# Attention of a gated cross-attention block as a software pipeline of tiles instead of pairs of tiles

**Profile.** How to read it: one execution, slowest core, us unless ns; L and a number is a source line. 1 busy time by engine, 2 the same in 40 slices (tenths; PEclk the granted TensorE clock), 3 DMA queues, 4 the chain that set the end, 5 groups by cost and what they waited for, 6 DMA issues and landing times.

```text
span 807.9 us, 15479 instructions
## 1 busy us (share of the span) xinstructions
PE 775.9 (96%) x5744; PEld 449.4 (56%) x5744; DVE 651.4 (81%) x1150; ACT 468.8 (58%) x751; POOL 300.7 (37%) x247
## 2 busy tenths in 40 slices
PE   4889999999999999989999999999999999999995
PEld 4577777777777777634444444444444444444442
DVE  6797878877888778859969879789699698876865
ACT  2468886666666664455655465476566554654751
POOL 2343338999999997212103003003021030302100
PEclk9979999999999999999999999999999999999998
DMA  8055552334243231000200201202102003011011
GB/s 302 1 209 158 165 170 60 102 103 129 55 128 104 52 78 27 2 1 6 40 7 27 79 1 47 60 0 71 33 16 81 7 19 84 0 52 52 1 39 66
DMA packets 76578, 53.21 MB, mean 66 GB/s; under 512 B 61696, under 2 KB 62208, under 8 KB 76544
## 3 DMA queue, kind: packets, MB, share of 16 engines
q1 hardware_dynamic: 76544, 52.78, 22.4%
HBM read 29.69 MB, written 8.39 MB: 47 GB/s over the span
## 4 chain that ended last, share of the span: by engine, by line
issue 49%; POOL 7%; DVE 0%; POOLq 0%
POOL xs L1171 6%; DVE t L1359 0%; POOL grs L1180 0%; POOLq L1121 0%; POOLq L1171 0%; DVE t L1383 0%; POOL g_rs L1164 0%; POOL t L1159 0%; POOLq L1182 0%; POOLq L1169 0%; POOL t L1154 0%; DVE gr L1363 0%; POOLq L1179 0%; POOL t L1157 0%; POOLq L623 0%
## 5 line engine op out<-in xcount | busy, mean ns | idle before, releaser
L1207 PE MATMUL R<-wt,gw 128*128 128x512 f16 x1024 | 236.7, 379 | 0.0
L1277 ACT ACTIVATE gf<-Z 128x512 f32<-128x512 f32 x128 | 75.6, 591 | 177.5 <-PE Z L1196 177.5
L1207 PEld LDWEIGHTS R<-wt,gw 128*128 128x128 f16 x1024 | 99.5, 98 | 119.5 <-issue 0.8
L1321 DVE SCALAR_TENSOR_TENSOR gw<-gf,wsc,gw 128x512 f16<-128x512 f32 x128 | 103.1, 806 | 51.2 <-ACT gw L1283 51.1
L1196 PE MATMUL Z<-g_xt,wt 128*128 128x512 f16 x512 | 117.9, 379 | 1.1 <-PEq L623 1.1
L1196 PE MATMUL Z<-g_xt_odd,wt 128*128 128x512 f16 x512 | 117.7, 379 | 0.0
L1180 POOL TENSOR_TENSOR grs<-ge,neg_half 128x4 f32<-128x4 f32 x8 | 8.1, 1015 | 238.4 <-DVE ge L1355 238.4
L219 PE MATMUL psum<-xt,wq 128*128 128x256 f16 x768 | 95.1, 275 | 1.7 <-DVE pr L1060 1.6
L1283 ACT ACTIVATE gw<-gf,wsc 128x512 f16<-128x512 f32 x128 | 92.4, 722 | 4.4
L789 PE MATMUL psum<-wo,ot 128*128 128x512 f16 x384 | 88.3, 379 | 4.3 <-DVE ot L981 4.3
L1196 PEld LDWEIGHTS Z<-g_xt,wt 128*128 128x128 f16 x512 | 49.9, 98 | 62.0 <-issue 2.0
(11 more groups left out here) (153 smaller groups left out, 1126.7 us busy)
## 6 DMA issues: line engine op xcount, KB each, us to landing
xs<-x SPq DMA_DIRECT2D x16, 512.0 KB, 5.4
wt<-w_ffn SPq DMA_DIRECT2D x8, 1024.0 KB, 5.9
wc<-w_ffn SPq DMA_DIRECT2D x16, 512.0 KB, 3.6
out<-ob SPq DMA_DIRECT2D x28, 256.0 KB, 2.2
wt<-wk_t SPq DMA_DIRECT2D x1, 1024.0 KB, 6.6
wt<-wq_t SPq DMA_DIRECT2D x1, 1024.0 KB, 8.9
wt<-wv_t SPq DMA_DIRECT2D x1, 1024.0 KB, 11.9
wt<-wo_t SPq DMA_DIRECT2D x1, 1024.0 KB, 13.5
```

Of the source, the lines that this page charges most:

```text
L1207: last = mm(R[tt][:, :], gw[:, a, h, tt * P:(tt + 1) * P], wpr[:, h, :], start=(h == 0 and a == 0), stop=(h == HB - 1 and a == 1))
L1277: a_.activation(gf[:, h % GR], Z[h % NZ][:, :], ACT.Gelu, scale=1.0 / X_SCALE).then_inc(gelu_done, 1)
L1321: v.scalar_tensor_tensor(gw[:, 1, h, :], gf[:, h % GR], wsc[:, h:h + 1], gw[:, 0, h, :], ALU.mult, ALU.subtract).then_inc(gw_ready, 1)
```

**Timings so far.**

- time, median of 3 (lowest to highest): 808.84 us (808.45 to 809.73)
- the profiled execution: its own time, its span: 809.43 us, 807.9 us
- PE busy of the span: 775.9 us, 96%
- DVE, ACT, POOL busy: 651.4, 468.8, 300.7 us
- PE busy in 150 to 190, 190 to 230, 230 to 270 us: 39.59 us of 40.00 in each
- DVE, ACT, POOL busy in 190 to 230 us: 32.22, 24.93, 38.21 us
- PE busy in 45 to 70, 70 to 90 us: 23.63 of 25.00, 18.98 of 20.00 us
- PE busy in 330 to 350 us: 15.80 of 20.00 us
- one pair in the steady stage, from project_o to project_o (196.62 to 215.26 us): 18.64 us
- high piece of q on ACT, low piece on DVE, each: 0.60, 0.69 us
- scores shifted on DVE (two maxima, two subtractions): 1.50 + 1.11 + 0.47 us

**Computes.**

```python
# x: (2, 2048, 512); ctx: (2, 77, 512); 16 heads of 32
def xattn(query, kv, w_q, w_k, w_v, w_o):
    q = (query @ w_q.T).reshape(B, T_q, 16, 32)
    k = (kv @ w_k.T).reshape(B, 77, 16, 32)
    v = (kv @ w_v.T).reshape(B, 77, 16, 32)
    attn = softmax(einsum('bqhd,bkhd->bhqk', q, k) * 32 ** -0.5, axis=-1)
    return einsum('bhqk,bkhd->bqhd', attn, v).reshape(B, T_q, 512) @ w_o.T

def ternary(W):                      # gamma = mean(|W|) + 1e-6
    Ws = W / gamma
    return sign(Ws) * minimum(round(abs(Ws)), 1.0)

def ffn(x, W_fc, ln_w, ln_b, W_proj):  # 512 -> 2048 -> 512
    h = gelu(x @ ternary(W_fc).T, approximate=False)
    return layernorm(h, ln_w, ln_b) @ ternary(W_proj).T

x = x + tanh(g_xattn[0]) * xattn(layernorm(x), ctx, w_q, w_k, w_v, w_o)
x = x + tanh(g_ffn[0]) * ffn(layernorm(x), W_fc, ln_w, ln_b, W_proj)
```

**Modification.** A turn now handles one tile (half a pair) instead of a pair. In the turn of tile n, PE makes the scores of n, the output projection of n-3, the transposed P of n-1, half of the q projection of the next pair, the transposed o of n-2, and the values of n-1, in this order. Each kind of product has its own PSUM banks: three for scores, T0 to T2 for P (two of them for values as well), Q and O. The transposed x and q are held twice, the second copy in the space of g_xt. Sums of absolute values are made one in each of the first eight turns, and the two thresholds come apart, at pairs 2 and 4, where each waits for its four sums; the chunks of ternary weights are spread from pair 2 to pair 14. On PE, ACT and DVE pairs 0 to 4 and 11 to 15 are written out, and six pairs run in a loop of two. Excerpts of the diff:

```diff
-xt = sb(att, "xt", [P, 2, DB, 2 * P], f16)
-q = sb(att, "q", [P, 2, DB, 2 * P], f16)
+lent = g_xt[:].rearrange("p a k n -> p (a k n)").rearrange("p (b a k n) -> p b a k n", b=2, a=2, k=DB)
+xts = (lent[:, 0], sb(att, "xt", [P, 2, DB, 2 * P], f16)[:])
+qs = (lent[:, 1], sb(att, "q", [P, 2, DB, 2 * P], f16)[:])
 axh = sb(att, "axh", [P, 2, 2, D], f16)
...
 sc_ps = psum[:, 0:3 * 512]
-X0, V1, T0, T1, V0 = (psum[:, 512 * n:512 * (n + 1)] for n in range(3, 8))
+T0, T1, T2, Q, O = (psum[:, 512 * n:512 * (n + 1)] for n in range(3, 8))
...
-    CHUNKS = (0, 0, 0, 0, 2, 1, 2, 1, 2, 1, 2, 1, 2, 1, 1, 0)
+    CHUNKS = (0, 0, 1, 1, 1, 2, 1, 1, 1, 2, 1, 1, 1, 2, 1, 0)
...
-    class Banks:
-        P_ = ((T0, T1, X0), (X0, V1, T1))
-        V_ = ((T0, T1), (X0, V1))
-        V_BOTH = (both(5), both(3))
-        OT = (T0, X0)
-        O = (T0, V0)
-    class LastBanks(Banks):
-        SC = psum[:, 3 * 512:6 * 512]
-        P_ = (tuple(sc_ps[:, 512 * n:512 * (n + 1)] for n in range(3)), (T0, T1, V0))
-        V_ = ((X0, V1), (T0, T1))
...
+    P_BANKS = (T0, T1, T2)
+    V_BANKS = (T0, T1)
+    V_BOTH = psum[:, 3 * 512:5 * 512].rearrange("p (a c) -> p a c", a=2)[:, :, 0:8 * VW].rearrange(
+        "p a (h c) -> p a h c", h=8)
+    GROUP = (Q, Q, sc_ps[:, 0:512], sc_ps[:, 512:1024])
+    OT_LAST, O_LAST = Q, sc_ps[:, 1024:1536]
+    NL = 2 * NP - 1
+    TURNS = 3
...
@@ -639,28 +627,31 @@
             def turn_x(i, s):
                 sp.wait_ge(ax_lo, 2 * (i - 2) + s + 1)
-                sp.wait_ge(q_prod, 2 * i)
-                sp.dma_start_transpose(xt[:, :, :, s * P:(s + 1) * P].rearrange("p a k n -> p (a k) n"),
+                sp.wait_ge(q_prod, 2 * i - 2)
+                sp.dma_start_transpose(xts[i % 2][:, :, :, s * P:(s + 1) * P].rearrange("p a k n -> p (a k) n"),
                                        axh[:, s].rearrange("p a n -> p (a n)")).then_inc(ax_turned[s], 16)
...
-                if i + 4 < NP:
-                    sp.wait_ge(x_in, 16 * i + 32)
-                    load_x(i + 4)
                 if i + 2 < NP:
                     turn_x(i + 2, 0)
                     turn_x(i + 2, 1)
+                if i < PW:
+                    load_sum(2 * i + 1)
+                if i + 5 < NP:
+                    sp.wait_ge(x_in, 16 * i + 48)
+                    load_x(i + 5)
+                if i:
+                    for c in range(sum(CHUNKS[0:i - 1]), sum(CHUNKS[0:i])):
+                        if c + 2 < NCHUNK:
+                            load_chunk(c + 2)
                 if i < PW - 1:
                     load_sum(2 * i + 2)
-                    load_sum(2 * i + 3)
...
                 if i == NP - 2:
                     group_rstd(0)
-                if i == PW:
-                    pool.wait_ge(thr_made, 1)
-                for c in range(sum(CHUNKS[0:i]), sum(CHUNKS[0:i + 1])):
+                chunks = range(sum(CHUNKS[0:i]), sum(CHUNKS[0:i + 1]))
+                for c in chunks[0:1]:
+                    ternarize(c)
+                if i >= 2:
+                    add_branch(2 * i - 3)
+                for c in chunks[1:]:
                     ternarize(c)
             weight_pieces()
+            add_branch(NL - 3)
...
-            def one_pair(i, first=False, gammas=False):
-                if not first:
-                    pe.wait_ge(shifted, 2 * i)
-                    scores(i, 0, sc_ps)
-                    project_o(i - 1, 1)
-                if gammas:
...
-                pe.wait_ge(shifted, 2 * i + 1)
-                scores(i, 1, sc_ps)
-                if not first:
-                    pe.wait_ge(x_done, 2 * i - 1)
...
-                    pe.wait_ge(thr_made, 1)
-                transpose_p(i, 0, Banks.P_[0])
-                project_q(i + 1, 0, V1, (1,), turned=not first)
-                if not first:
-                    pe.wait_ge(x_done, 2 * i)
-                project_q(i + 1, 1, V0, (0,), turned=not first)
-                weigh_v(i, 0)
-                transpose_p(i, 1, Banks.P_[1], (0, 1))
-                project_q(i + 1, 1, V0, (1,), turned=not first, products=(0, 1))
-                transpose_p(i, 1, Banks.P_[1], (2,))
-                transpose_o(i, 0)
-                weigh_v(i, 1)
-                project_q(i + 1, 1, V0, (1,), turned=not first, products=(2,))
-                if first:
+            def gamma_sums(w):
+                pe.wait_ge(asum_done, w + 1)
+                mm(Q[:, 0:1], ones[:], asum2[:, w:w + 1], start=True, stop=True).then_inc(g_prod, 1)
+            def half(i, s, par, n=None, gamma=None):
+                n = 2 * i + s
+                known = n if isinstance(n, int) else 4
+                if known:
+                    pe.wait_ge(shifted, n)
+                    scores(i, s, par, sc_ps)
+                if gamma is not None:
+                    pe.wait_ge(q_ready, n + 2)
+                    gamma_sums(gamma)
+                if known == 3:
                     pe.wait_ge(wo_lo, 1)
-                project_o(i, 0)
-                transpose_o(i, 1)
-            def last_pair(i):
...
+            def last_half(s):
+                n = NL - 1 + s
+                pe.wait_ge(shifted, n)
+                scores(NP - 1, s, 1, sc_ps)
+                project_o(n - 3, 1 - s)
+                transpose_p(n - 1, 1 - s)
+                transpose_group(s)
+                transpose_o(n - 2, s)
+                weigh_v(n - 1, 1 - s)
             pe.wait_ge(pr_zero, 1)
-            one_pair(0, first=True)
-            with pe.Fori(1, PW) as i:
-                one_pair(i)
-            one_pair(PW, gammas=True)
-            with pe.Fori(PW + 1, NP - 1) as i:
-                one_pair(i)
-            last_pair(NP - 1)
+            for i in range(PW + 1):
+                half(i, 0, i % 2, gamma={PW // 2: 0, PW: 1}.get(i))
+                half(i, 1, i % 2)
+            with pe.Fori(0, TURNS) as m:
+                for k in range(2):
+                    for s in range(2):
+                        half(2 * m + PW + 1 + k, s, (PW + 1 + k) % 2)
+            for i in range(PW + 1 + 2 * TURNS, NP - 1):
+                half(i, 0, i % 2)
+                half(i, 1, i % 2)
+            last_half(0)
+            last_half(1)
+            project_o(NL - 2, 1)
+            transpose_p(NL, 1)
+            transpose_o(NL - 1, 0)
+            transpose_group(2)
+            transpose_group(3)
+            weigh_v(NL, 1)
+            project_o(NL - 1, 0, products=(0,))
+            transpose_o(NL, 1, to=OT_LAST)
+            project_o(NL - 1, 0, products=(1, 2))
+            project_o(NL, 1, to=O_LAST)
         @block.scalar
         def _(act):
             a = nc.scalar
-            def exp(i, s):
...
-            def one_pair(i, sums=False, norm_ahead=True, first=False, second=False):
-                exp(i, 0)
-                if not first:
-                    o_out(i - 1, 1, second)
-                if sums and i:
-                    abs_sum(i, 0)
-                p_high(i, 0, Banks.P_[0])
-                q_high(i + 1, 0, V1)
-                exp(i, 1)
-                p_high(i, 1, Banks.P_[1])
-                o_high(i, 0)
-                q_high(i + 1, 1, V0)
+                a.copy(g_xt[:, 0, :, tt * P:(tt + 1) * P], GROUP[tt].rearrange("p (k n) -> p k n", k=DB)).then_inc(g_xt_hi, 1)
+            def abs_sum(c):
+                act.wait_ge(wf_in[c % 2], 16 * (c // 2) + 16)
+                a.activation(wf[:, 2 + c % 2], wf[:, 2 + c % 2], ACT.Abs, accum_out=asum[:, c:c + 1]).then_inc(abs_done, 1)
...
+            def half(i, s, par, norm_ahead=True, sums=False):
+                n = 2 * i + s
+                known = n if isinstance(n, int) else 8
+                if known >= 3:
+                    o_out(n - 3, 1 - s, known - 3)
+                if known >= 1:
+                    p_high(n - 1, 1 - s)
+                exp(n, s)
+                q_high(i + 1, s, 1 - par, Q)
+                if known >= 2:
+                    o_high(n - 2, s)
+                if norm_ahead:
+                    scale_x_on_act(i + AHEAD, s)
                 if sums:
-                    abs_sum(i, 1 if i else 0)
-                o_high(i, 1)
...
+            def last_half(s):
+                n = NL - 1 + s
+                o_out(n - 3, 1 - s, n - 3)
+                p_high(n - 1, 1 - s)
+                exp(n, s)
+                group_high(s)
+                o_high(n - 2, s)
...
-                one_pair(i)
-            one_pair(NP - 3, norm_ahead=False)
-            one_pair(NP - 2, norm_ahead=False)
-            last_pair(NP - 1)
+            for i in range(PW + 1):
+                half(i, 0, i % 2, sums=(i < PW))
+                half(i, 1, i % 2, sums=(i < PW))
+            with act.Fori(0, TURNS) as m:
+                for k in range(2):
+                    for s in range(2):
+                        half(2 * m + PW + 1 + k, s, (PW + 1 + k) % 2)
+            for i in range(PW + 1 + 2 * TURNS, NP - 1):
+                half(i, 0, i % 2, norm_ahead=(i + AHEAD < NP))
```

(132 more changed lines are left out.)

297 lines of the change are left out of this document (111 added, 186 removed).

**Outcome.** The kernel now needs 0.75% more time.

The changed kernel takes 814.8 us (median of 5, 813.43 to 817.05) against 809.15 us (median of 5) for the kernel before: a ratio of 1.0075, 95% interval 1.0054 to 1.0096. It is slower, by about 6 us; the profiled execution (813.43 us, span 811.9 us) is the fastest of the five, 4.0 us above the one profiled before.

A forecast was written before the change was run, and what follows sets the result against it. PE was taken to set the pace of steady attention, 39.59 of 40 us busy. The sum was 808.8 - 5.5 + 0.8 - 2.3 + 2.0 + 4.4 = 808.2 us, lowered to 807.4 for partly hidden threshold waits, range 803.5 to 811.5.

The forecast's parts named there:

- the fill of the pipeline: First turns of attention: pipeline not full, a tile's DVE work of about 7.9 us against 6.6 of PE, costing 2.0 us net.
- the end of attention: Last turns of attention: new fillers stand where PE waited 0.83, 1.42 us and some shorter waits, winning 2.3 us.
- the waits for the thresholds: Gamma products: PE waits about 2.2 us, twice, for ACT's sum of absolute values, last in its turn, costing 4.4 us.
- the steady stage: Attention's repeating turns: PE's 0.37 us wait before the output projection goes in each of 15 turns, winning 5.5 us.
- the new short path from q to the scores: Between a pair's last q product and its scores: a new wait, allowed 0.06 us a pair, 0.8 us in all.
- may be partly hidden: Allowance on PE's two gamma waits: they may cost less than summed, so the total went from 808.2 to 807.4 us.
- The strongest way to a slower kernel: Attention's pairs: POOL or q's short path delays each by 0.6 us, 9 us less 5.5 won, about 812 us; slower 0.23.

**Why the prediction was wrong.**

The forecast was 807.4 us, range 803.5 to 811.5, with faster as the likeliest outcome. The time is 814.8 us, 0.75% above the kernel before, and 7.4 us above the forecast. Of these, 3.1 us lie in the fill of the pipeline (5.1 measured, 2.0 forecast), 2.0 in the end of attention (0.3 won, 2.3 forecast) and 1.0 in the waits for the thresholds (4.6 against 3.6), while the steady stage did 0.4 better than forecast (5.1 won, 4.7 forecast). The remaining 1.7 us belong to no term of the forecast, and mostly to executions without a trace.

**The main cause** is that the steady stage, which the pipeline improves, wins 5 us, while two places that have nothing to do with its pace lose 10: the fill of the pipeline, that is its first turns (5.1 us in the traces), and the two gamma products, from which the thresholds of the ternary weights come (4.6 us). Measured by undoing: with only the gamma product moved behind the output projection and the transposed P of its own turn, the kernel took 810.8 us; with only ACT's and DVE's order in the first turns changed, 812.66 us; with both and the order in the last two turns changed, 805.81 us, 0.5% under the kernel before (ratio 0.9952, 0.9936 to 0.9969). So the pipeline is a gain in itself, which its first turns and its gamma products turned into a loss. The last turns cost no more than in the kernel before; moving their pieces of o is a gain on top. What moves of this kind would give the kernel before was not measured.

**The steady stage: right.** The step was that the 0.37 us that PE loses in each pair in front of the output projection goes, for 5.5 us, less 0.8 us for the new short path from q to the scores. A pair fell from 18.64 to 18.23 us, 0.41 us, which is 5.1 us over the 12 pairs between the first turns and the last, and the short path costs nothing: the profile shows no wait of PE between 130 and 325 us. q's last product is followed by 1.70 us of transposed o and values, and the scores start without delay.

**The gamma products: right in size, by a reading that was wrong, and the correction was wrong too.** The step was a wait of 2.2 us twice, 4.4 us, since ACT's sum of absolute values ends late in its turn. PE waited 1.94 us twice, and with the product's own start the output projection behind it started 2.31 us late each time, 4.6 us in all. The size was partly luck: it was put down to four scalings of 0.80 us in front of the sum, which is how many a pair of the kernel before has, and there a sum also stands in front of them; a turn of the changed kernel has two (79.38 and 80.08 us), and its sum ends at 82.78 us, 2 us after the scores that stand in front of the product. That these waits "may be partly hidden", for which 0.8 us was taken off, had no row behind it. A part of it that was not seen: one can't simply wait one turn longer. With the products one turn later the kernel took 813.65 us, only 1 us less, because POOL then stood 8.77 and 8.58 us for the thresholds, and ACT 6.2 us for POOL's additions around 180 us. With the same products moved inside their turn the kernel took 810.8 us, 4.0 us less, of which the traces show 2.8 at the products themselves.

**The fill: the step that failed.** The step was that the first turns, with half of their products missing, are bound by about 7.9 us of DVE's work against 6.6 us of PE's, for 2.0 us. They cost 5.1 us net, by another mechanism. The step had the work of the engines as its measure, and not their waits; the 7.9 us were too high as well, as DVE's turn for the third tile, with no idle time in it, lasts 7.0 us (65.08 to 72.12). In program order, DVE takes the statistics of x's pair 3 ahead of the first tile's shift and stands 3.87 us for their load, then 2.16 us for the next one; ACT takes the scalings of pair 3 and the first sum of absolute values ahead of the first tile's P, and stands for the transposed x of pair 2; in the kernel before those scalings stood at the end of a whole pair, and DVE's statistics of pair 3, behind the first shift, waited 0.63 us. While ACT stands for one thing it does not take up what is ready further on in its program: with DVE's waits taken away ACT did nothing for 7.44 us, in the last 5.9 of which the first tile's transposed P lay ready in PSUM. The Trainium skill, in "TensorE: Matmul & The Clock Gate", in the table at its head, has the queues of ScalarE, VectorE and GpSimdE as strict FIFO, while TensorE's may pull weight loads ahead. For ACT the trace agrees, with these 7.44 us. The two waits ran side by side: with DVE's taken away alone, PE waited 7.83 us for the pieces of P and the kernel took 818.86 us; with ACT's taken away alone, 814.4 us; with both, the third tile's scores came 7 us earlier and the time was 812.66 us, 2.1 us less. That is not all of the 5.1: the first turns then still had a wait of 2.23 us for the pieces of P and slow matmuls behind it. A sum of busy times could not show this, since both engines were idle in it.

**The clock: not in the sum.** PE's idle time in the fill was counted once, but it is paid again. The granted clock is 0.50 of full speed when attention starts, which is the level of 1.2 GHz. In the kernel before PE is then busy without a gap and the clock is 0.81 in 50 to 54 us and 1.00 from there; in the changed one PE stands 2.94 us, and the clock is 0.77, 0.65 and 0.92 in the three stretches of 4 us from 50 us on, so that ten blocks of P took 2.39 us and 24 q matmuls 3.31, against 1.25 and 2.78 us in the later turns. With DVE's waits taken away alone, PE stood 7.83 us, and the clock was 0.60 in 58 to 62 and 0.50 in 62 to 66 us. The Trainium skill says in "TensorE: Matmul & The Clock Gate", section "What's actually happening", that "the default state is throttled, and activity releases the throttle"; these rows agree. This is also the likeliest reason for the wider spread of the times (813.43 to 817.05 us, mean clock 0.978 to 0.987), but where the slower executions lost their clock is in no trace.

**The end: a step that failed too.** The step was that new fillers take up PE's waits of 0.83 and 1.42 us, for 2.3 us won. The end won 0.3 us, since other waits came in their place: with the shorter ones they were 3.3 us in all before and are 3.0 us now. The two turns of the last pair have no q projection, which is 2.62 of a turn's 9.12 us on PE, and the pieces of o stood behind the exponentials and the feed-forward group's pieces, so PE waited 0.35 and 1.56 us there besides 1.04 us at the very end. With the pieces of o put first the waits of 0.35 and 1.56 us went, the trace was 1.9 us shorter there, and the kernel took 812.6 us, 2.2 us less.

**The strongest way to a slower kernel,** named as POOL or the path through q holding each pair back, did not happen; the loss lies wholly outside the steady stage. POOL's closeness was real, though, and came out once the thresholds were moved a turn later.

What stays open: of the 5.6 us between the medians of the two kernels, the traces place 4.3 (attention) less 0.3 (set-up); the rest, 1.6 us, belongs to executions without a trace.

**What to carry to other kernels.**

When a loop is turned into a deeper pipeline, write out the first and last turns engine by engine and ask of each wait what stands behind it in that engine's program order; a load or a DMA that is harmless in the steady stage stands in front of everything in turn 0. Where two engines wait side by side, removing one wait can show nothing, or make it worse, so the test is to remove both. Put a product that waits for another engine's last work of a turn in the middle of its own turn, not at the start, before moving it to a later one: something may be waiting for its result.

**What the runs showed of the hardware.**

- A stall in the fill was followed by a low granted clock: after 7.83 us of idle PE it was 0.50 of full speed in 62 to 66 us, and 18 score matmuls took 1.34 us against 0.78; after 2.23 us (ACT's and DVE's order changed) they took 1.34 us as well. After the waits of 1.94 us in front of the gamma products it was 1.00, and the output projection took 2.75 us.
- An idle time of 1.56 us in the last turns was not followed by a low clock in the changed kernel (1.00 in 338 to 342 us, and the next output projection took 2.76 us), but was in the execution profiled with the gamma product inside its turn (0.63 in 334 to 338 us): 4.45 us for the same 12 matmuls. The same wait can cost 1.7 us more or nothing.
- The first q product of attention, the same 24 matmuls behind the same set-up, took from 2.79 to 5.30 us in the traces: 2.79 where the granted clock was 1.00 in 46 to 50 us, 5.30 where it was 0.50.
